# Masking and row maximum of a softmax unit on VectorE: two passes of 512 columns, or four operations of 128

## The chip, the cores and the metric

The kernel runs on 8 cores of one Trainium2 chip (two dies, cores 0 to 3 and 4 to 7). Each core works on its own eighth of the batch, and no core waits for another. The metric is the device time in microseconds of the slowest core. The kernel before takes 409.53 us, the median of three runs (408.69 to 411.59).

## The reference

The input x has 64 graphs of 128 nodes with 512 features, and adj is a 0/1 matrix of 128 x 128 for each graph with ones on the diagonal. All arithmetic is fp32.

```
h   = relu(layernorm(x))
# layer 0, edges attend to nodes, mask = adj transposed
edge = ln(attn(h Wq, h Wk, h Wv, mask=adj^T) + h)
# layer 1, nodes attend to edges, mask = adj
node = ln(h + attn(h Wq2, edge Wek, edge Wev, mask=adj))
out  = x + ln(node + gelu(node W1 + b1) W2 + b2)

attn: 8 heads of 64 columns
scores = q k^T / sqrt(64);  scores = where(mask > 0, scores, -inf)
w = softmax(scores over the last axis);  result = w v
```

Of the softmax, this document is about two steps: putting the mask onto the scores, and taking each row's maximum, which is subtracted ahead of the exponential.

## The kernel before

A core has 8 graphs in two groups of four. For each group the kernel does the attention of layer 0, the "bridge" (normalizing, transposing and projecting the edge features) and the attention of layer 1. The feed-forward part of both groups comes last. The matrix products with 512 columns split each operand into a high and a low part and run three matmuls (high x high, high x low, low x high), so TensorE has a great many of them.

**A softmax unit** is one graph, one layer and every second head: four heads (HU = 4) of 128 x 128 scores, which fill one PSUM bank of 128 partitions x 512 columns. There are 2 groups x 2 layers x 8 = 32 units. Heads 0, 2, 4, 6 make the even unit of a graph and heads 1, 3, 5, 7 the odd one. Each parity has a PSUM bank for scores (ps_scores), a buffer prob in SBUF and a bank for the result.

A unit passes through these lines:

- TensorE, line 1045: 16 matmuls write the scores of a pair of units (8 heads). Before them TensorE waits for the semaphore s_masked, which says that the unit that used the bank before has been read.
- VectorE, line 882 (step "shift"): prob = scores + mask for all four heads at once. The mask of a graph is 128 x 128 in SBUF, 0 or -1e30, and is broadcast over the heads. It increments s_masked.
- VectorE, line 885: peak = the maximum of prob over the last axis, 128 x 4. It increments s_peak.
- VectorE, line 887: prob = prob - peak, peak broadcast over 128 columns. It increments s_shift.
- ScalarE, line 750 (step "exp"): prob = exp(prob * SCALE).
- TensorE, line 1054 (step "pt"): four transposes of prob into PSUM; ScalarE, line 739, copies them to probT.
- TensorE, line 1067 (step "av"): products with the values, with a column of ones that gives the row sums.
- VectorE, lines 895 and 901 (step "norm"): reciprocal of the sums and multiplication with it. GpSimd, line 632, adds h.

After the second unit of a graph VectorE takes layer norm statistics (lines 796 and 798), GpSimd works out the factors, ScalarE applies them (line 756) and TensorE transposes the row (line 970). VectorE also evacuates the value projections with their bias (line 839) and makes the low parts of the feed-forward weights (line 919).

The order on each engine is written out by hand: attention_steps(g) makes one list of steps for a group, every engine walks that list, and takes from it what is its own. Between two units' steps stand "half" steps, each half of a projection tile (six matmuls of 512 columns, line 1001), so that TensorE has work while VectorE and ScalarE are at a unit. The transposes of a unit stand one unit behind its shift. SyncE issues the loads in the order of the same list. It reloads a layer's mask for the second group once s_masked shows that the layer's last unit has been masked.

Of the kernel before, what the change touches and what calls it, by code (L numbers as in the profile page):

```python
# [25 lines left out]
ALU = mybir.AluOpType  # L26
ACT = mybir.ActivationFunctionType
AX = mybir.AxisListType

CORES = 8  # L30
P = 128
# [4 lines left out]
HU = H // 2  # L36
# [6 lines left out]
LN_EPS = 1e-5  # L43
SCALE = HD ** -0.5
MASKED = -1e30
LINE = 128

LAYER_UNITS = 2 * GB
# [277 lines left out]
def wait_alone(eng, sem, value):  # L326

    if value > 0:
        eng.wait_ge(sem, value)
        eng.nop(nofuse=True)  # L330

def build(nc, x, adj_by_layer, w, cols, bias_rows, n2, w1, w2, ffn_cols, ffn_rows, out):
# [10 lines left out]
    with ctx:  # L344
        def sb(name, shape, dt=F32, scope=ctx, align=32):
            return scope.enter_context(nc.sbuf_tensor(name, shape, dt, align_bytes=align))

        def sem(name):
            return ctx.enter_context(nc.semaphore(name))
# [13 lines left out]
        peak, recip = sb("peak", [P, 2, HU]), sb("recip", [P, 2, HU])  # L363
# [9 lines left out]
        with ExitStack() as scope:  # L373
            proj_q2, proj_ek = sb("proj_q2", [P, KT, R], F32, scope, LINE), sb("proj_ek", [P, KT, R], F32, scope, LINE)
            val_ev = sb("val_ev", [P, GB, H, HV], F32, scope)
# [4 lines left out]
            mask = [sb(f"mask{layer}", [P, GB, P], F32, scope) for layer in range(2)]  # L380
        act_hi = [sb(f"act_hi{i}", [P, R], F32R, ctx, LINE) for i in range(2)]
        act_lo = [sb(f"act_lo{i}", [P, R], F32R, ctx, LINE) for i in range(2)]
        w2_end = [sb(f"w2_end_{part}", [P, KT, D], F32R, ctx, LINE) for part in ("hi", "lo")]
        nT_b = [sb(f"nT_b_{part}", [P, KT, R], F32R, ctx, LINE) for part in ("hi", "lo")]
        shift3 = sb("shift3", [P, D])
# [56 lines left out]
        s_adj, s_mask, s_masked = [sem(f"s_adj{layer}") for layer in range(2)], sem("s_mask"), sem("s_masked")  # L442
# [1 line left out]
        s_xfirst = [sem(f"s_xfirst{i}") for i in range(2)]  # L444
        s_hin = [sem(f"s_hin{i}") for i in range(2)]
        s_hagain = sem("s_hagain")
        s_scores, s_peak, s_shift, s_exp = sem("s_scores"), sem("s_peak"), sem("s_shift"), sem("s_exp")
        s_pt, s_pt_evac = sem("s_pt"), sem("s_pt_evac")
        s_av, s_recip, s_norm, s_add = sem("s_av"), sem("s_recip"), sem("s_norm"), sem("s_add")
        s_tile = sem("s_tile")  # L450
# [343 lines left out]
        def _(dve):  # L794
# [48 lines left out]
            def make_mask(run):  # L843
                g, layer = divmod(run, 2)
                wait_alone(dve, s_adj[layer], g * 16 + 16)
                nc.vector.tensor_scalar(mask[layer][:, :, :], mask[layer][:, :, :], 0.0, MASKED,
                                        ALU.is_le, ALU.mult).then_inc(s_mask, 1)
# [23 lines left out]
            for step in steps:  # L871
                if step[0] == "shift":

                    unit = step[1]
                    layer, v = divmod(unit % UNITS, LAYER_UNITS)
                    src = ps_scores[unit % 2][:, :].rearrange("p (j k) -> p j k", j=HU)
                    dst = prob[unit % 2][:, :].rearrange("p (j k) -> p j k", j=HU)
                    dve.wait_ge(s_scores, unit + 1)
                    wait(dve, s_pt, unit - 1)
                    if v == 0:  # L880
                        dve.wait_ge(s_mask, unit // LAYER_UNITS + 1)
                    nc.vector.tensor_tensor(dst, src, mask[layer][:, v // 2, :].unsqueeze(1).broadcast_to([P, HU, P]),  # L882
                                            ALU.add).then_inc(s_masked, 1)
                    dve.wait_ge(s_masked, unit + 1)
                    nc.vector.tensor_reduce(peak[:, unit % 2, :], dst, AX.X, ALU.max).then_inc(s_peak, 1)  # L885
                    dve.wait_ge(s_peak, unit + 1)
                    nc.vector.tensor_tensor(dst, dst, peak[:, unit % 2, :].unsqueeze(2).broadcast_to([P, HU, P]),  # L887
                                            ALU.subtract).then_inc(s_shift, 1)
                elif step[0] == "norm":

                    unit = step[1]
                    run, b, par = unit // LAYER_UNITS, (unit % LAYER_UNITS) // 2, unit % 2
                    src = ps_av[par][:, 0:HU * HV].rearrange("p (j d) -> p j d", d=HV)
# [273 lines left out]
```

## Time and profile before

| | |
|---|---|
| median of 3 runs | 409.53 us |
| lowest and highest | 408.69 and 411.59 us |
| the profiled execution's own time | 408.96 us |
| its span, slowest core (core 2) | 407.0 us |
| spans of all cores | 405.2 to 407.0 us |
| granted clock of the cores | 0.993 to 0.997 |
| TensorE busy | 391.9 us, 96% |
| VectorE busy | 246.1 us, 60% |
| ScalarE busy | 172.4 us, 42% |
| GpSimd busy | 104.8 us, 26% |

The span is the time from the first to the last instruction of a core. PE is TensorE's matmuls, PEld its weight loads (beside the matmuls), DVE is VectorE, ACT ScalarE, POOL GpSimd and SP SyncE. Rows for operations give line, engine, operation, output<-inputs by the program's names, shapes (partitions x elements), the count, the busy time, the mean time of one in ns, and the idle time of the engine just before them with what ended it. The shares are means over the whole span.

### The profile page before, as it was taken

The numbers are of one execution on the slowest core, as the hardware profiler recorded it, in microseconds if no ns is written. First come the engines' busy times: TensorE is split into PE (matmuls) and PEld (weight loads), VectorE is DVE, ScalarE is ACT, GpSimd is POOL, SyncE is SP. The second block draws the span as 40 slices with busy tenths as digits, with TensorE's granted clock in tenths as the row PEclk, the third lists the DMA queues.
The fourth block names the chain that finished last, engine by engine and source line by source line (L and its number), as shares of the span: only waits on it lengthen the run. The fifth ranks groups of instructions, "written<-read, shape, count | busy, mean of one in ns | idle before, by whom it ended". The sixth has DMA issues, their size and how long they took to land.

```text
span 407.0 us, 5866 instructions; the slowest of 8 cores (405.2 to 407.0 us)
## 1 busy us (share of the span) xinstructions
PE 391.9 (96%) x2132; PEld 328.1 (81%) x2132; DVE 246.1 (60%) x429; ACT 172.4 (42%) x306; POOL 104.8 (26%) x157
## 2 busy tenths in 40 slices
PE   7898999999999999999999999999999999999992
PEld 7686888878888888887888887788888888888881
DVE  3726888561566579965467875754972856313165
ACT  3447456635244557766735676432421011111110
POOL 4400033221023223231001233004940119800025
PEclk9999999999999999999999999999999999999997
DMA  8996000130003134261112412326100014000002
GB/s 205 237 256 233 2 27 28 27 103 0 2 26 101 56 105 104 82 185 48 53 52 77 130 54 77 119 64 186 48 1 0 27 52 129 2 0 2 0 0 104
DMA packets 18316, 30.55 MB, mean 75 GB/s; under 512 B 2032, under 2 KB 4080, under 8 KB 18288
## 3 DMA queue, kind: packets, MB, share of 16 engines
q1 hardware_dynamic: 18288, 30.18, 25.5%
q8 instruction: 17, 0.28, 0.3%
q14 instruction: 11, 0.09, 0.1%
HBM read 27.03 MB, written 3.15 MB: 74 GB/s over the span
## 4 chain that ended last, share of the span: by engine, by line
PE 79%; DMA 7%; DVE 6%; ACT 3%; POOL 2%; issue 1%; SPq 0%; POOLq 0%; DVEq 0%
PE bank L1001 45%; PE bank L1010 19%; PE bank L1067 6%; DMA proj_q<-in_w_q 4%; PE bank L1045 4%; PE bank L1054 4%; PE bank L970 2%; DMA h_row<-in_x 2%; ACT row L756 1%; DMA x_row<-in_ffn_w 1%; DVE w_v_lo L822 1%; POOL row L666 1%; ACT w_q_hi L701 1%; DVE peak L885 1%; DVE prob L887 1%
## 5 line engine op out<-in xcount | busy, mean ns | idle before, releaser
L632 POOL TENSOR_TENSOR row<-row,h_row 128x256 f32<-128x256 f32 x32 | 24.0, 749 | 129.2 <-DVE row L901 129.2
L783 ACT ACTIVATE proj_k<-bank,bias_up 128x512 f32<-128x512 f32 x24 | 16.6, 690 | 79.7 <-PE bank L1001 79.7
L1001 PE MATMUL bank<-hT_hi,w_q_hi 128*128 128x512 f32 x96 | 39.6, 413 | 0.7 <-DVE w_q_lo L822 0.4
L926 DVE CAST act_hi<-proj_k 128x512 fp32r<-128x512 f32 x24 | 15.0, 627 | 38.2 <-PE bank L1010 37.8
L1001 PE MATMUL bank<-hT_hi,w_q_lo 128*128 128x512 f32 x96 | 37.7, 393 | 0.0
L1001 PE MATMUL bank<-hT_lo,w_q_hi 128*128 128x512 f32 x96 | 37.4, 390 | 0.0
L750 ACT ACTIVATE prob<-prob 128x512 f32<-128x512 f32 x32 | 20.1, 629 | 32.3 <-DVE prob L887 32.3
L739 ACT ACTIVATE probT<-bank 128x512 f32<-128x512 f32 x32 | 19.1, 596 | 26.4 <-PE bank L1054 26.3
L882 DVE TENSOR_TENSOR prob<-bank,mask 128x512 f32<-128x512 f32 x32 | 21.9, 684 | 3.3 <-PE bank L1045 3.1
L658 POOL TENSOR_SCALAR var_out<-mv_out 128x1 f32<-128x1 f32 x8 | 5.1, 638 | 72.2 <-DVE mv_out L946 72.2
L887 DVE TENSOR_TENSOR prob<-prob,peak 128x512 f32<-128x512 f32 x32 | 22.4, 700 | 1.1
L928 DVE TENSOR_TENSOR act_lo<-proj_k,act_hi 128x512 fp32r<-128x512 f32 x24 | 22.4, 935 | 0.8
L885 DVE TENSOR_REDUCE peak<-prob 128x4 f32<-128x512 f32 x32 | 22.0, 686 | 1.1
L1001 PEld LDWEIGHTS bank<-hT_hi,w_q_hi 128*128 128x128 f32 x96 | 18.1, 188 | 5.2 <-POOL w_q_lo L606 1.2
L1001 PEld LDWEIGHTS bank<-hT_hi,w_q_lo 128*128 128x128 f32 x96 | 18.0, 188 | 4.1
L895 DVE RECIPROCAL recip<-bank 128x4 f32<-128x4 f32 x32 | 5.6, 174 | 25.7 <-PE bank L1067 25.6
L1001 PE MATMUL bank<-hT_hi,w_k_hi 128*128 128x512 f32 x48 | 19.5, 406 | 1.3 <-ACT proj_k L715 1.3
L1054 PE MATMUL bank<-ident,prob 128*128 128x128 f32 x128 | 20.2, 280 | 0.4 <-ACT prob L750 0.3
L1001 PEld LDWEIGHTS bank<-hT_lo,w_q_hi 128*128 128x128 f32 x96 | 18.1, 189 | 3.1
L1001 PE MATMUL bank<-hT_hi,w_k_lo 128*128 128x512 f32 x48 | 18.9, 393 | 0.0
L1001 PE MATMUL bank<-hT_lo,w_k_hi 128*128 128x512 f32 x48 | 18.7, 390 | 0.0
L1067 PEld LDWEIGHTS bank<-val_ev,probT 128*128 128x128 f32 x128 | 16.8, 191 | 1.3
(192 smaller groups left out, 1050.7 us busy)
## 6 DMA issues: line engine op xcount, KB each, us to landing
x_row<-in_ffn_w SPq DMA_DIRECT2D x32, 256.0 KB, 2.7
h_row<-in_x SPq DMA_DIRECT2D x18, 256.0 KB, 2.6
val_v<-in_x SPq DMA_DIRECT2D x8, 256.0 KB, 4.1
x_row<-in_x SPq DMA_DIRECT2D x6, 256.0 KB, 4.3
proj_q<-in_w_v SPq DMA_DIRECT2D x4, 256.0 KB, 7.0
proj_ek<-in_w_q SPq DMA_DIRECT2D x1, 1024.0 KB, 10.6
val_ev<-in_w_k SPq DMA_DIRECT2D x1, 1024.0 KB, 15.3
proj_q<-in_w_q SPq DMA_DIRECT2D x1, 1024.0 KB, 17.3
```

Source lines behind the costliest of these rows:

```text
L632: nc.gpsimd.tensor_tensor(dst, dst, parity_heads(h_row[b % 2][:, :], par), ALU.add).then_inc(s_add, 1)
L739: nc.scalar.activation(probT[:, :], ps_probT[:, :], ACT.Copy).then_inc(s_pt_evac, 1)
L750: nc.scalar.activation(prob[unit % 2][:, :], prob[unit % 2][:, :], ACT.Exp, scale=SCALE).then_inc(s_exp, 1)
L783: nc.scalar.activation(act_f(f), ps_tile[n % 2][:, :], ACT.Gelu, bias=bias_up[:, t:t + 1]).then_inc(s_gelu, 1)
L882: nc.vector.tensor_tensor(dst, src, mask[layer][:, v // 2, :].unsqueeze(1).broadcast_to([P, HU, P]), ALU.add).then_inc(s_masked, 1)
L885: nc.vector.tensor_reduce(peak[:, unit % 2, :], dst, AX.X, ALU.max).then_inc(s_peak, 1)
L887: nc.vector.tensor_tensor(dst, dst, peak[:, unit % 2, :].unsqueeze(2).broadcast_to([P, HU, P]), ALU.subtract).then_inc(s_shift, 1)
L928: nc.vector.tensor_tensor(lo, act_f(f), hi.bitcast(F32), ALU.subtract).then_inc(s_act, 1)
L1001: last = nc.tensor.matmul(ps_tile[n % 2][:, :], lhsT, rhs, start=(k == 0 and i == 0), stop=(k == KT - 1 and i == 2))
L1010: mm = nc.tensor.matmul(ps_down[b][:, :], a[:, b * P:(b + 1) * P], c[t], start=(start and i == 0), stop=(stop and i == 2))
L1054: last = nc.tensor.transpose(ps_probT[:, j * P:(j + 1) * P], prob[unit % 2][:, j * P:(j + 1) * P], ident[:, :])
L1067: last = nc.tensor.matmul(ps_av[par][:, j * HV:(j + 1) * HV], probT[:, j * P:(j + 1) * P], (val_ev if layer else val_v)[:, b, 2 * j + par, ...
```

## The change

In the step "shift", the addition over four heads and the maximum over four heads are replaced by four operations tensor_tensor_reduce, one for each head. Each reads a head's 128 columns of scores from PSUM and the mask from SBUF, writes scores + mask (times 1.0) to prob, and writes the maximum of what it wrote, started from -3e38, to one column of peak. There is no wait between the four. The last one increments s_masked, and the subtraction waits for that. The semaphore s_peak is gone. Nothing else changes: the subtraction, the step lists and all other engines are as before.

```diff
 MASKED = -1e30
+LOWEST = -3e38
...
-        s_scores, s_peak, s_shift, s_exp = sem("s_scores"), sem("s_peak"), sem("s_shift"), sem("s_exp")
+        s_scores, s_shift, s_exp = sem("s_scores"), sem("s_shift"), sem("s_exp")
...
                     if v == 0:
                         dve.wait_ge(s_mask, unit // LAYER_UNITS + 1)
-                    nc.vector.tensor_tensor(dst, src, mask[layer][:, v // 2, :].unsqueeze(1).broadcast_to([P, HU, P]),
-                                            ALU.add).then_inc(s_masked, 1)
+                    for j in range(HU):
+                        masked = nc.vector.tensor_tensor_reduce(dst[:, j, :], src[:, j, :], mask[layer][:, v // 2, :], 1.0, LOWEST,
+                                                                ALU.add, ALU.max, peak[:, unit % 2, j:j + 1])
+                    masked.then_inc(s_masked, 1)
                     dve.wait_ge(s_masked, unit + 1)
-                    nc.vector.tensor_reduce(peak[:, unit % 2, :], dst, AX.X, ALU.max).then_inc(s_peak, 1)
-                    dve.wait_ge(s_peak, unit + 1)
                     nc.vector.tensor_tensor(dst, dst, peak[:, unit % 2, :].unsqueeze(2).broadcast_to([P, HU, P]),
                                             ALU.subtract).then_inc(s_shift, 1)
```

## Rows read from the trace of the kernel before

**Rows 1.** The page: busy time by engine, and the chain that ended last.

```profile
PE 391.9 (96%) x2132; PEld 328.1 (81%) x2132; DVE 246.1 (60%) x429; ACT 172.4 (42%) x306; POOL 104.8 (26%) x157
...
PE 79%; DMA 7%; DVE 6%; ACT 3%; POOL 2%; issue 1%; SPq 0%; POOLq 0%; DVEq 0%
```

**Rows 2.** Windows of the attention stretch, core 2: length, then busy us by engine.

```profile
core 2: us, PE busy (x) PEld busy (x) DVE busy (x) ACT busy (x) POOL busy (x), PEclk, DMA share, GB/s
42.00:90.00 48.00, 47.93 (x305) 41.02 (x306) 35.77 (x71) 25.78 (x48) 12.46 (x26) 1.00 0.14 40
90.00:154.00 64.00, 64.00 (x405) 54.65 (x404) 36.26 (x70) 30.23 (x49) 12.78 (x27) 1.00 0.16 46
154.00:165.00 11.00, 10.89 (x77) 9.59 (x76) 10.29 (x21) 7.79 (x14) 3.23 (x6) 1.00 0.42 107
165.00:210.00 45.00, 44.23 (x256) 36.98 (x255) 29.32 (x56) 27.76 (x59) 6.46 (x13) 1.00 0.29 82
210.00:243.00 33.00, 32.69 (x215) 28.23 (x214) 24.73 (x49) 21.06 (x35) 7.78 (x15) 1.00 0.33 95
sum 201.00, PE 199.74 PEld 170.47 DVE 136.37 ACT 112.62 POOL 42.70; mean PE 39.95 PEld 34.09 DVE 27.27 ACT 22.52 POOL 8.54
```

**Rows 3.** Waits of TensorE from 42 to 243 us: total us, times, longest.

```profile
PE bank L970 <- ACT row L756: 0.8, 1, 0.8
PE bank L1054 <- ACT prob L750: 0.3, 1, 0.3
```

**Rows 4.** The page's groups: the two passes that go, and the subtraction.

```profile
L882 DVE TENSOR_TENSOR prob<-bank,mask 128x512 f32<-128x512 f32 x32 | 21.9, 684 | 3.3 <-PE bank L1045 3.1
...
L887 DVE TENSOR_TENSOR prob<-prob,peak 128x512 f32<-128x512 f32 x32 | 22.4, 700 | 1.1
...
L885 DVE TENSOR_REDUCE peak<-prob 128x4 f32<-128x512 f32 x32 | 22.0, 686 | 1.1
```

**Rows 5.** VectorE's timeline at unit 3: start us, length us, instruction.

```profile
53.88 0.43 DVE L901 TENSOR_TENSOR row<-bank,recip 128x256 f32<-128x256 f32 x1
54.22 0.68 DVE L882 TENSOR_TENSOR prob<-bank,mask 128x512 f32<-128x512 f32 x1
54.94 0.69 DVE L885 TENSOR_REDUCE peak<-prob 128x4 f32<-128x512 f32 x1
55.66 0.69 DVE L887 TENSOR_TENSOR prob<-prob,peak 128x512 f32<-128x512 f32 x1
56.27 0.69 DVE L796 BATCH_NORM_STATS2 st_row<-row 128x6 f32<-128x512 f32 x1
```

**Rows 6.** VectorE's groups by form: its shortest instructions.

```profile
L895 DVE RECIPROCAL recip<-bank 128x4 f32<-128x4 f32 x32 | 5.6, 174 | 25.7 <-PE bank L1067 25.6
...
L798 DVE BATCH_NORM_AGGREGATE mv_row<-st_row 128x2 f32<-128x6 f32 x16 | 2.9, 182 | 1.7
...
L849 DVE MEMSET val_v<- 128x32 f32 x1 | 0.1, 85 | 0.8 <-PEq L1157 0.8
```

**Rows 7.** Timelines: exponential and transposes of units 0, 20 and 24.

```profile
44.58 0.63 ACT L750 ACTIVATE prob<-prob 128x512 f32<-128x512 f32 x1 [2.05 <-DVE prob L887]
...
45.41 0.60 PE L1054 MATMUL bank<-ident,prob 128*128 128x128 f32 x4
...
162.48 0.63 ACT L750 ACTIVATE prob<-prob 128x512 f32<-128x512 f32 x1 [0.24 <-DVE prob L887]
...
163.17 0.66 PE L1054 MATMUL bank<-ident,prob 128*128 128x128 f32 x4
...
207.87 0.64 ACT L750 ACTIVATE prob<-prob 128x512 f32<-128x512 f32 x1 [4.58 <-DVE prob L887]
...
208.57 0.65 PE L1054 MATMUL bank<-ident,prob 128*128 128x128 f32 x4
```

**Rows 8.** Timeline: unit 19's mask addition, and the next pair's scores.

```profile
155.60 0.68 DVE L882 TENSOR_TENSOR prob<-bank,mask 128x512 f32<-128x512 f32 x1
...
157.60 1.26 PE L1045 MATMUL bank<-proj_k,proj_q 64*128 64x128 f32 x16
```

## The prediction

> **What bounds the kernel now.** I read the engine totals first, then the attention stretch by windows, then TensorE's waits, then the three VectorE passes and what stands behind them. The totals give TensorE 391.9 of 407.0 us and VectorE 246.1; the chain that ended last is 79% TensorE and 6% VectorE [rows 1]. The changed code runs only from 42 to 243 us. There TensorE is busy 199.74 of 201 us at a granted clock of 1.00, and its whole idle time is 1.26 us; VectorE is busy 136.37 us, 68%, but 10.29 of 11 us in the densest window, 154 to 165 [rows 2]. Of TensorE's idle time in this stretch one wait, 0.3 us for an exponential, lies behind the changed passes; the other, 0.8 us, is for a layer norm's rescaling [rows 3]. So the attention part is bound by TensorE, and a softmax unit's VectorE time matters only through how late its exponential ends.
>
> **What the change removes.** Each of the 32 units loses the 512-wide mask addition (684 ns) and the maximum (686 ns) [rows 4]. What counts is the time from the start of the addition to the start of the subtraction: 54.22 to 55.66, 1.44 us, of which 0.04 us at each step is the semaphore wait [rows 5]. The subtraction itself stays.
>
> **What it adds.** Four 128-wide operations with one PSUM and one SBUF input, each with a maximum written per partition. No such operation is in the trace, so I bound it.
> The main part: without a wait between them, a 256-wide VectorE operation is followed after 0.34 us (53.88 to 54.22) and a 512-wide one after 0.61 us (55.66 to 56.27) [rows 5]. The slope is 0.27 us per 256 columns, so 128 columns give 0.34 - 0.135 = 0.205 us per step; waited for in full, the 256-wide one's 0.43 less 0.135 is 0.29 us.
> The maximum's output: below, it costs nothing (it leaves with the pass). Above, it is a small instruction of its own with full length, such as the reciprocal or the moments' aggregate, 0.17 to 0.18 us; the shortest VectorE row of all is a memset, 0.085 us [rows 6]. I take the memset, as the row nearest to an instruction that reads no tensor and writes little.
> Below: 3 x 0.205 + 0.29 + 0.04 for the wait = 0.95 us, that is 0.49 us less than 1.44. Above: 4 x (0.29 + 0.18) + 0.04 = 1.92 us, 0.48 us more. My value: 4 x (0.205 + 0.085) + 0.085 for the last one to finish + 0.04 = 1.29 us, 0.15 us less per unit, 4.8 us of VectorE time over 32 units.
> That the output costs an instruction at all is what the Trainium skill says (VectorE: DVE Perf Modes, section on two Vector instructions with no wait between them): an operation that writes out its accumulator is two instructions, the second without inputs. No row here shows one. Left out, my sum would be 0.95 us; with it, 1.29 us.
> The two passes take 684 and 686 ns for 512 columns [rows 4], the 256-wide operation 0.43 us [rows 5], so about a quarter of a wide pass is a fixed cost that four narrow ones pay four times. A second rule of the skill goes further in this: the same page (section on the TRN2 errata) has that cost paid per instruction, 58 cycles plus one per column from SBUF and 120 plus one per column from PSUM, and advises tiles of at least 512 elements. As an estimate from that page the two passes cost (632 + 570)/0.96 = 1.25 us and the four with their read-outs 4 x (248 + 59)/0.96 = 1.28 us: nothing won. The maximum, which reads SBUF, measures 686 ns against that estimate's 594, so the trace does not bear the figure out, and my sum keeps to the rows.
>
> **Where the 0.15 us goes.** The exponential starts 0.03 us behind the subtraction, and TensorE transposes its result. I take as slack the time from an exponential's end to its transpose. It is never below 0.06 us, so that is the hand-over itself. Two of the 32 units stand at that floor behind VectorE: unit 20 (exponential 162.48 + 0.63, transpose 163.17) and unit 24 (207.87 + 0.64, transpose 208.57); unit 0 has 0.14 us above it (44.58 + 0.63, 45.41) [rows 7]. Only unit 20 makes TensorE itself wait, and this is the 0.3 us of [rows 3]; unit 24's predecessor matmuls end about then. Two more units at the floor, 28 and 30, are held by ScalarE's own queue and not by the subtraction. So at best a gain of 0.2 to 0.3 us; for the other 31 units VectorE's time saved is idle time gained, and costed at nothing. Its cover is TensorE's own matmuls; were TensorE ever short of them, each unit would gain its 0.15 us, 4.8 us in all.
> VectorE gets free earlier for what is queued behind: normalization, statistics, the evacuation of value tiles, low parts of prepared weights. Of the 1.26 us of idle TensorE time, the 0.8 us wait for the rescaled row [rows 3] stands behind norm, GpSimd's addition and statistics, not behind a shift, so I give it nothing.
>
> **The release that moves the other way.** s_masked came with the end of the addition, 0.68 us after its start; now it comes with the last of the four, at about 1.25 us (0.91 to 1.9 by the bounds). The next pair's score matmuls wait for it because it frees the PSUM bank. The tightest case is unit 19: addition at 155.60 + 0.68, scores at 157.60 [rows 8], 1.32 us later; the smallest of the fifteen such gaps that I read is 1.27 us. A release 0.57 us later leaves 0.7 us, and even the upper bound is 1.22 us later and still in time. Costed at nothing, covered by the transposes and half a tile's matmuls in front of the scores. Nothing new stands queued behind the wait for s_masked on VectorE: the wait for s_peak is gone, its place is taken. SyncE's mask reload also waits for s_masked, and it is used a layer later.
>
> **Sum.** The profiled execution took 408.96 us with a span of 407.0, so 1.96 us lie around the span; it is 0.57 us below the median of 409.53. Less 0.25 us for unit 20: 408.7 against 408.96, which is **409.3** against the median.
>
> **Rivals.**
> *The cover holds: no change.* 0.83, my forecast. For it: the whole TensorE idle time of the stretch [rows 2]. The low end is all of that idle time gone, 409.53 - 1.26 = 408.3, which is also why a gain of over 1% (4.1 us) is nearly excluded; I leave 0.03 for it. The high end is my upper bound of 0.48 us more per unit. I took it against the slack of every unit above the floor: nine lie under 0.48 us (units 20, 24, 0, 18, 1, 17, 3, 19, 4 with 0, 0, 0.14, 0.23, 0.29, 0.33, 0.34, 0.34, 0.39; first and last in time are in [rows 7]). The sum is 9 x 0.48 - 2.06 = 2.3 us, and since VectorE has no idle time between units 19 and 20 the second carries both delays, 0.5 us more: 2.8, or 412.3.
> *Slower: the per-head operation is dear.* One mechanism: the exponential's end on ScalarE slips past TensorE's turn for the transpose, first at units 20, 24 and 0, and then TensorE idles. It costs over 1% once the unit is 0.69 us longer than now (ten units under 0.69 us: 10 x 0.69 - 2.66 = 4.2 us), that is at 2.13 us or about 0.53 us per head. For it: 4 to 8 instructions take the place of 2, and an operation that folds two inputs, a scale and a running maximum may run slower per column than any row here. If each column took twice as long, a head would cost 0.205 + 0.13 + 0.18 = 0.52 us and more with waits inside; at 1.0 us per unit extra the sum is about 7.7 us, 417. The Trainium skill's rule (VectorE: DVE Perf Modes, rules for kernel authors) goes this way: don't fuse for speed, keep the number of operations low. Against it: my upper bound, made of full lengths, reaches only 0.47 us per head. 0.14.
> *The saving is not there at all, or less.* If the read-outs eat it, the unit stays at 1.4 us: 409.5. This is inside the first case.
> *The later release of the score bank becomes the wait.* It decides from a last release 1.27 us later than now, at a unit cost near 1.95 us, and before that the slower exponential would already show; inside the second case.
>
> **Numbers.** What a measurement of this kernel can tell from no change is about 1%, 4.1 us. Predicted 409.3. The range runs from 408.0 (all the idle time of the stretch gone, and a little spread of the median) to 413.0 (the upper bound and 0.7 us towards the dear operation), and leaves out most of the second case. Faster by over 1% 0.03, within 1% 0.83, slower by over 1% 0.14.
>
> **What would show it.** A head's step of 0.29 us (0.205 without a read-out) and 1.29 us from the first of the four to the subtraction; VectorE busy some 241 us or below, depending on how overlapping rows are counted; TensorE's idle time between 42 and 243 us within 0.5 us of 1.26; the wait of the transposes for the exponential gone or smaller; scores never waiting for the masked release. I am wrong if a head costs over 0.5 us, if TensorE waits for the exponential in several units, or if the span falls by more than 1.3 us.

## The result, and the profile after

The changed kernel takes 408.50 us (median of 20 runs) against 409.38 us for the kernel before, a ratio of 0.9976 with a 95% interval of 0.9964 to 0.9987: about 1.0 us less. Ratios and their intervals leave out the few executions in which a die ran at a lower granted clock and took some per cent longer. By the bound of 1% this is no change, as forecast; the range of 408.0 to 413.0 holds it. But the step is four times the 0.25 us that the sum gave, and most of it does not come from where the sum put it.

First the page of the changed kernel, beside [rows 1]: busy time by engine, the two groups that replace the two passes of [rows 4], and the subtraction (the read-out's row is from the groups by form).

```profile
PE 391.9 (97%) x2132; PEld 329.1 (81%) x2132; DVE 234.2 (58%) x621; ACT 172.7 (43%) x306; POOL 105.4 (26%) x157
...
L884 DVE CUSTOM_DVE_ANT_0 prob<-bank,mask 128x128 f32<-128x128 f32 x128 | 29.4, 286 | 4.3 <-PE bank L1046 4.3
L888 DVE TENSOR_TENSOR prob<-prob,peak 128x512 f32<-128x512 f32 x32 | 23.6, 738 | 1.1
L884 DVE DVE_READ_ACCUMULATOR2_ANT peak<- 128x1 f32 x128 | 10.6, 83 | 0.0
```

TensorE's busy time is the same to the tenth. VectorE has 11.9 us less, although it has 192 instructions more. The read-out of the maximum is an instruction of its own, 83 ns, as the Trainium skill says (VectorE: DVE Perf Modes, section on two Vector instructions with no wait between them). What it costs is in the timeline of unit 3, core 0 (start us, length us):

```profile
53.77 0.28 DVE L884 CUSTOM_DVE_ANT_0 prob<-bank,mask 128x128 f32<-128x128 f32 x1
53.98 0.08 DVE L884 DVE_READ_ACCUMULATOR2_ANT peak<- 128x1 f32 x1
53.98 0.29 DVE L884 CUSTOM_DVE_ANT_0 prob<-bank,mask 128x128 f32<-128x128 f32 x1
54.19 0.09 DVE L884 DVE_READ_ACCUMULATOR2_ANT peak<- 128x1 f32 x1
54.19 0.29 DVE L884 CUSTOM_DVE_ANT_0 prob<-bank,mask 128x128 f32<-128x128 f32 x1
54.40 0.08 DVE L884 DVE_READ_ACCUMULATOR2_ANT peak<- 128x1 f32 x1
54.40 0.29 DVE L884 CUSTOM_DVE_ANT_0 prob<-bank,mask 128x128 f32<-128x128 f32 x1
54.61 0.08 DVE L884 DVE_READ_ACCUMULATOR2_ANT peak<- 128x1 f32 x1
54.73 0.69 DVE L888 TENSOR_TENSOR prob<-prob,peak 128x512 f32<-128x512 f32 x1
```

A head steps on after 0.21 us, and its read-out starts at the same instant as the next head's pass. From the first head to the subtraction it is 0.96 us, where [rows 5] have 1.44.

TensorE's waits from 42 to 243 us and the windows, core 0, stand beside [rows 3] and [rows 2]:

```profile
PE bank L1055 <- ACT prob L751: 0.9, 2, 0.6
PE bank L971 <- ACT row L757: 0.8, 1, 0.8
```

```profile
154.00:165.00 11.00, 11.00 (x81) 9.77 (x81) 8.99 (x39) 7.17 (x13) 3.23 (x6) 1.00 0.44 121
165.00:210.00 45.00, 44.22 (x253) 37.01 (x253) 28.22 (x79) 28.34 (x60) 6.48 (x13) 1.00 0.34 86
210.00:243.00 33.00, 32.13 (x213) 27.68 (x212) 21.64 (x84) 20.31 (x35) 7.97 (x16) 1.00 0.32 84
sum 201.00, PE 199.26 PEld 170.14 DVE 123.71 ACT 112.29 POOL 43.17; mean PE 39.85 PEld 34.03 DVE 24.74 ACT 22.46 POOL 8.63
```

In the densest window the idle time of TensorE is gone: 11.00 of 11.00 us on every core, where it was 10.89 or 10.90. What waits for exponentials remains after 210 us, and those exponentials are late in ScalarE's own queue (units 28 and 30). Its size says nothing of the change, as it differs from core to core: 0.2 to 0.8 us in all before, 0.2 to 1.1 us after. No score matmul waits for s_masked.

**Where the microsecond is.** Spans differ by more than the effect, because the start does: on the eight cores the first scores begin between 39.2 and 41.0 us before and between 39.4 and 40.6 after. So I split each core's span at fixed instructions, from the views of single lines (first and last start). Core 0 before, then core 0 after:

```profile
L1045 PE MATMUL bank<-proj_k,proj_q x128: 272/272/373, 39.7 to 166.1; 64*128 64x128 f32 x128
L1067 PE MATMUL bank<-val_v,probT x128: 217/275/276, 46.0 to 178.8; 128*128 128x65 f32 x128
L962 DVE SCALAR_TENSOR_TENSOR row<-row,rstd_out,val_v x2: 750/750/750, 399.9 to 401.8; 128x512 f32<-128x512 f32 x2
```

```profile
L1046 PE MATMUL bank<-proj_k,proj_q x128: 272/272/373, 40.6 to 166.7; 64*128 64x128 f32 x128
L1068 PE MATMUL bank<-val_v,probT x128: 217/275/275, 46.8 to 179.4; 128*128 128x65 f32 x128
L963 DVE SCALAR_TENSOR_TENSOR row<-row,rstd_out,val_v x2: 751/752/752, 400.6 to 402.5; 128x512 f32<-128x512 f32 x2
```

A is from the first scores to the last value product of the third run of units (178.8 - 39.7 = 139.1, and 138.8 after), and holds units 0 to 23. B is from the first scores to the last transpose of a unit. C is from there to the last matmul of the feed-forward part, D from there to the start of VectorE's last operation, E from there to the end of the span (406.0 - 401.8 = 4.2, and 405.9 - 402.5 = 3.4 after). Medians of eight cores, us:

| kernel | A | B | C | D | E |
|---|---|---|---|---|---|
| before | 139.1 | 202.7 | 155.1 | 4.1 | 4.2 |
| changed | 138.8 | 202.6 | 155.1 | 4.1 | 3.4 |
| e4_four_adds | 138.8 | 202.4 | 155.2 | 4.1 | 3.3 |
| e7_fill64 | 138.9 | 202.7 | 158.3 | 4.1 | 3.3 |
| e8_after_fill64 | 138.6 | 201.8 | 158.3 | 4.1 | 4.2 |
| e9_fill128 | 139.0 | 202.7 | 158.3 | 4.1 | 4.2 |
| e5_long | 143.3 | 208.0 | 158.3 | 4.1 | 4.2 |
| e11_fill64_last | 139.1 | 202.9 | 155.1 | 4.1 | 3.3 |
| e13_place | 138.9 | 202.9 | 158.3 | 4.1 | 4.2 |
| e12_nomax | 138.8 | 202.3 | 155.1 | 4.5 | 3.3 |
| e10_waits | 138.9 | 202.5 | 155.1 | 4.1 | 3.4 |

The table is made of rounded figures and good to 0.1 us. From the unrounded starts E is 4.22 us before and 3.33 after, so what is called 0.8 us below is nearer to 0.9. A and E differ by 0.2 us or less between the cores of nearly every kernel (one core of the changed kernel has 139.1 in A, one of e13 has 4.4 in E), so 0.3 and 0.8 us are clear in them; B varies by over 1 us from core to core in one kernel, and decides nothing here. The change gives 0.3 us in A, as predicted, and 0.8 us in E, after VectorE's last operation, where no changed line runs. How much of the 0.3 us is left at the end of B, one profiled execution can't tell: the medians are 202.7 and 202.6, and 202.3 to 202.5 in three other kernels with a shorter unit (e4, e12, e10).

What stands in E is the last store. The transfers from 403.5 us to the end, core 0, before and then after:

```profile
q1 hardware_dynamic: 135, 0.24, 26.6%
q14 instruction: 1, 0.01, 0.8%
```

```profile
q1 hardware_dynamic: 144, 0.26, 27.9%
```

Before, one 8 KB packet of instructions (q14) goes out while the store's own packets (q1) are on their way: it starts at 404.21 us and takes 0.34. After, there is no such fetch: on all eight cores before, and on none after. The store itself, from issue to landing (the last figure, in us), core 0 before and then after:

```profile
out<-row SPq DMA_DIRECT2D x1, 256.0 KB, 3.0
```

```profile
out<-row SPq DMA_DIRECT2D x1, 256.0 KB, 2.0
```

A store reports its landing in 16 parts. Before, 15 of them are in by 404.62 us and the last one comes at 405.56; after, all 16 come between 405.20 and 405.38. The program ends when the last is in, so the fetch costs time by holding up a part of the last store, and nothing waits for the instructions themselves. All eight cores agree: 2.9 to 3.0 us before, 2.0 to 2.2 after. Why only one part is late was not shown; that it shares a DMA engine with the fetch is a guess. VectorE's program has grown by 192 instructions (5,866 profiled instructions before, 6,058 after). This gave a theory that has nothing to do with softmax.

### The profile page after: what moved, and what is told of

The parts are those of the page before. It is cut to its first block, busy times and chain, and to the rows that moved or that the text cites. A ratio compares the mean times of both kernels' runs of the same rounds, so it can differ in the third digit from the quotient of the medians.

```text
span 405.9 us, 6058 instructions; the slowest of 8 cores (403.9 to 405.9 us)
## 1 busy us (share of the span) xinstructions
PE 391.9 (97%) x2132; PEld 329.1 (81%) x2132; DVE 234.2 (58%) x621; ACT 172.7 (43%) x306; POOL 105.4 (26%) x157
## 4 chain that ended last, share of the span: by engine, by line
PE 85%; DMA 4%; POOL 3%; DVE 3%; ACT 2%; issue 1%; SPq 1%; POOLq 0%; DVEq 0%
PE bank L1002 50%; PE bank L1011 19%; PE bank L1068 6%; PE bank L1046 4%; PE bank L1055 4%; DMA proj_ek<-in_w_q 3%; PE bank L971 2%; DMA x_row<-in_ffn_w 1%; ACT row L757 1%; POOL w_q_lo L607 1%; POOL row L667 1%; POOL ln_row L596 1%; POOL var_out L659 0%; SPq L513 0%; ACT w_q_hi L702 0%
## 5 line engine op out<-in xcount | busy, mean ns | idle before, releaser
L884 DVE CUSTOM_DVE_ANT_0 prob<-bank,mask 128x128 f32<-128x128 f32 x128 | 29.4, 286 | 4.3 <-PE bank L1046 4.3
L888 DVE TENSOR_TENSOR prob<-prob,peak 128x512 f32<-128x512 f32 x32 | 23.6, 738 | 1.1
L1068 PEld LDWEIGHTS bank<-val_v,probT 128*128 128x128 f32 x128 | 16.8, 191 | 1.3
```

What stands on the lines that cost most here:

```text
L884: masked = nc.vector.tensor_tensor_reduce(dst[:, j, :], src[:, j, :], mask[layer][:, v // 2, :], 1.0, LOWEST, ALU.add, ALU.max, peak[:, un ...
L1068: last = nc.tensor.matmul(ps_av[par][:, j * HV:(j + 1) * HV], probT[:, j * P:(j + 1) * P], (val_ev if layer else val_v)[:, b, 2 * j + par, ...
```

## The experiments

### e1, e2 and e3: empty instructions

```diff
                     nc.vector.tensor_tensor(lo, act_f(f), hi.bitcast(F32), ALU.subtract).then_inc(s_act, 1)
+                    for _ in range(6):      # 4 in e2; 2 in e3, on the changed kernel
+                        dve.nop(nofuse=True)
```

> The kernel before, with 192 empty VectorE instructions (6 behind each of the 32 splits of the feed-forward part, where VectorE has idle time): as many instructions as the change adds to VectorE's program (6 per unit, 32 units). No arithmetic is changed. Theory A, the length of VectorE's program: before fetches 8 KB of instructions after its last store has landed, at 404.4 us on core 0, and the changed kernel does not; so here too the time from the start of the last group of matmuls to the end falls from 8.8 to 7.9 us, and the run is 0.8 us (0.2%) shorter than before, with the attention part as before (139.1 us from the first scores to the last value product of the third run of units). Theory B, the fused passes make the whole gain: nothing changes, 8.8 us and a ratio of 1.000.

> The kernel before, with 128 empty VectorE instructions in the same places (4 behind each split), which is 8 KB, one fetch of instructions. Theory A (what counts is where the program's end falls within a fetched block, not how long it is): the end falls where it fell before, the late fetch stays, 8.8 us from the last group of matmuls to the end, ratio 1.000. Theory C (any added instructions shorten the end): 7.9 us and 0.998.

> The changed kernel, with 64 empty VectorE instructions in the feed-forward part (2 behind each split). With the change's own 192 these are 256, two fetches of 8 KB. Theory A: the late fetch comes back, the end takes 8.8 us instead of 7.9, and only the attention's gain is left: 0.3 us, a ratio of 0.999 to before. Theory B: the gain of the change stays, 0.998.

Measured: e1 1.0000 (0.9986 to 1.0013), e2 1.0008 (0.9991 to 1.0025), e3 0.9968 (0.9946 to 0.9990); A, C and E as in the kernel each was made from. This tests nothing: the page of e1 counts as many instructions as the page before, and e3 as many as the changed kernel.

```profile
span 408.0 us, 5866 instructions; the slowest of 8 cores (404.9 to 408.0 us)
```

The fetches say the same. The pages count q14's packets, here of the kernel before and then of the changed one:

```profile
q14 instruction: 11, 0.09, 0.1%
```

```profile
q14 instruction: 12, 0.10, 0.1%
```

e1 and e2 have 11 as well and e3 has 12, where each should have had one more. An empty instruction that carries no wait did not reach the program. So e1 and e2 are two more measurements of the kernel before, and e3 one of the changed kernel. The expectation of e1 puts the fetch behind the landing of the last store; by the rows above it goes out among the store's packets.

### e4: four additions, no maximum

```diff
-                    nc.vector.tensor_tensor(dst, src, mask[...].broadcast_to([P, HU, P]), ALU.add).then_inc(s_masked, 1)
+                    for j in range(HU):
+                        masked = nc.vector.tensor_tensor(dst[:, j, :], src[:, j, :], mask[layer][:, v // 2, :], ALU.add)
+                    masked.then_inc(s_masked, 1)
...
-                    nc.vector.tensor_reduce(peak[:, unit % 2, :], dst, AX.X, ALU.max).then_inc(s_peak, 1)
-                    dve.wait_ge(s_peak, unit + 1)
```

> Four plain mask additions of 128 columns, one per head, and no row maximum at all (the subtraction subtracts zeros), with 64 + 32 minus nothing empty instructions so that VectorE's program is 128 instructions longer than before (96 additions more, 32 maxima fewer, 64 empty ones). It shows what the written maximum costs. If the read-out is hidden behind the next head's pass: from the first addition to the subtraction 0.95 us, as with the fused operation (0.96). If it costs its 0.085 us each: 0.62 to 0.7 us. The late fetch stays by theory A, so the run is 0.3 us shorter than before: 0.999.

(Left out of the diff: peak is set to zero once, and the empty instructions.) Measured: 0.9978 (0.9963 to 0.9993). At unit 3:

```profile
52.60 0.88 DVE L885 TENSOR_TENSOR prob<-bank,mask 128x128 f32<-128x128 f32 x4
53.51 0.69 DVE L888 TENSOR_TENSOR prob<-prob,peak 128x512 f32<-128x512 f32 x1
```

From the first addition to the subtraction it is 0.91 us, against 0.96 with the maximum. Folding and reading out four maxima costs 0.05 us per unit in all: only the last read-out shows. A falls to 138.8 as with the change. The empty instructions having dropped out, the program is 96 - 32 = 64 instructions longer than before (two more for zeroing), half a block as the changed one is, and E is 3.3 us: with no fused operation in it.

### e7, e8 and e9: memsets instead

```diff
+        filler = sb("filler", [P, 128], mybir.dt.uint8)
         st_out, mv_out = sb("st_out", [P, 2, 6]), sb("mv_out", [P, 2, 2])
...
                     nc.vector.tensor_tensor(lo, act_f(f), hi.bitcast(F32), ALU.subtract).then_inc(s_act, 1)
+                    for i in range(2):      # 4 in e9; e8 is the changed kernel with 2
+                        nc.vector.memset(filler[:, 2 * f + i:2 * f + i + 1], 0)
```

> The kernel before, with 64 memsets of one column behind the splits of the feed-forward part (2 each; they write a byte that nobody reads). The empty instructions of the first three runs did not reach the program (its instruction count stayed), so this is the first run that really moves the end of VectorE's program. Theory A (the program's end against the fetched blocks of 8 KB, 128 instructions): before and the change differ by 192, which is 64 more than a whole block, so 64 alone must give the short end: 3.4 us from VectorE's last operation to the end instead of 4.2, no fetch there, run 0.8 us shorter (0.998), attention as before (139.1 us). Theory B (the fused passes make it): 4.2 us and 1.000.

> The changed kernel with the same 64 memsets: 256 instructions more than before, two whole blocks. Theory A: the fetch at the end comes back, 4.2 us; the attention keeps 138.8 us; run 0.3 us shorter than before, 0.999. Theory B: 3.4 us and 0.998 as the changed kernel.

> The kernel before with 128 memsets (4 behind each split), one whole block more. Theory A: the end stays at 4.2 us with its fetch, 1.000. Theory C (a longer program is enough): 3.4 us, 0.998.

Measured: e7 1.0047 (1.0023 to 1.0071), e8 1.0051 (1.0032 to 1.0071), e9 1.0067 (1.0042 to 1.0093). Theory A's E came out in all three, on every core to 0.1 us: 3.3, 4.2 and 4.2 us. So did the block: q14 has 11 packets in e7, 12 in e9 and 13 in e8, against 11 before and 12 in the changed kernel, one more for each 128 instructions added. In e8, the changed kernel with all its softmax gain, the late fetch is back; its transfers from 405 us to the end, core 0:

```profile
q1 hardware_dynamic: 324, 0.57, 32.7%
q14 instruction: 1, 0.01, 0.4%
```

The last store takes 2.9 to 3.0 us in e8 and e9, on every core, and 2.0 to 2.1 us in e7. Rival B would have kept 3.4 there, rival C would have shortened e9. But all three are slower than expected by the same 3.2 us, in C, where nobody had expected anything.

### e11 and e13: why the feed-forward part became slower

e11 is e7 with the tile (64 bytes, as many as are used) allocated behind all others; e13 is the kernel before with the unused tile alone, where e7 has it.

```diff
         shift3 = sb("shift3", [P, D])
+        filler = sb("filler", [P, 64], mybir.dt.uint8)      # e11
```

> The kernel before with the 64 memsets of e7_fill64, their tile allocated behind all others, so that no other tile's address moves. In e7_fill64, e8_after_fill64, e9_fill128 and e5_long the feed-forward part took 158.3 us instead of 155.1 whatever the number of memsets was. Theory P (the 128 bytes of the tile, allocated in front of others, moved their addresses): 155.1 us here, with the short end of 3.4 us, ratio 0.998. Theory M (the memsets themselves, behind each split, cost it): 158.3 us again, 1.005.

> The kernel before, with the unused tile of 128 bytes allocated in front of the output statistics as in e7_fill64, and no memset. Theory P: 158.3 us of feed-forward part, end 4.2 us, 1.008. Theory M: as before, 1.000.

Measured: e11 0.9972 (0.9949 to 0.9995), C 155.1; e13 1.0079 (1.0053 to 1.0105), C 158.3. The 128 bytes cost 3.2 us, and the memsets nothing. TensorE has one wait in C, of 0.7 to 0.8 us, in both as in the kernel before; what differs is the time per matmul. The window from 360 to 380 us, core 0, of the kernel before and then of e13:

```profile
360.00:380.00 20.00, 20.00 (x90) 16.54 (x89) 4.75 (x9) 2.76 (x4) 0.00 (x0) 1.00 0.00 1
```

```profile
360.00:380.00 20.00, 20.00 (x87) 16.11 (x87) 4.48 (x8) 2.06 (x3) 0.00 (x0) 1.00 0.00 1
```

In the same 20 us, at the same granted clock, 90 matmuls against 87. From start to start a matmul took 227 ns there, and 228 to 239 in e13. In A the misplaced tile goes the other way: 138.9 in e13, with nothing else changed, against 139.1. So A is compared here only between kernels with the tiles at the same place.

e11 is also the cleanest test of theory A. It keeps both old passes, its A is that of the kernel before (139.1), its E is 3.3 (its last store takes 2.0 to 2.1 us), and its ratio is that of the changed kernel: 64 memsets of one byte per partition are worth as much as the fused passes, as far as intervals of 0.1 to 0.2% each way can tell.

### e12: no maximum at all

```diff
-                    nc.vector.tensor_reduce(peak[:, unit % 2, :], dst, AX.X, ALU.max).then_inc(s_peak, 1)
-                    dve.wait_ge(s_peak, unit + 1)
```

> The kernel before without the row maximum (the subtraction subtracts zeros), so that a unit is 0.72 us shorter up to its subtraction, half as much again as the change's 0.48, with 32 memsets in the last tile, so that VectorE's program is as long as before but for two instructions. Theory S (TensorE had one wait for a late exponential to give): the attention's first part takes 138.8 us as with the change, no more; feed-forward part 155.1; the end 4.2 us or, if the two instructions cross the block's edge, 3.4. Ratio 0.999 (or 0.997). Rival V (a shorter unit always shortens the run): 0.72/0.48 x what the change gave in the attention, 0.45 us there.

(Left out of the diff: peak is set to zero once, and 32 memsets in a tile behind all others make up for the maxima.) Measured: 0.9967 (0.9939 to 0.9994). From the addition to the subtraction it is 0.71 us instead of 1.44, and A is 138.8 again. Half as much again taken off the unit gives nothing: TensorE had one such wait to lose.

The program is two instructions longer than before, and D + E is 7.8 us instead of 8.3. The late fetch is still there, on all eight cores, but earlier: it starts within 0.2 us of the issue of the last store and ahead of its packets, where it starts 1.5 to 1.6 us behind the issue in the kernel before. The store then takes 2.0 to 2.2 us. This separates the fetch from its effect: what costs the 0.8 us is the meeting with the store. In D, VectorE stands idle for 0.89 us ahead of its last operation on core 0, against 0.52 in the kernel before; that this too is the edge of the block is likely and not shown.

### e10: a wait between the heads

```diff
                                                                 ALU.add, ALU.max, peak[:, unit % 2, j:j + 1])
+                        if j < HU - 1:
+                            masked.then_inc(s_head, 1)
+                            dve.wait_ge(s_head, (HU - 1) * unit + j + 1)
```

> The changed kernel with a semaphore wait between one head and the next, so that pass, read-out and wait follow each other. It shows what the overlap is worth that the trace shows between a read-out and the next head's pass. By the rows of the changed kernel a waited head takes 0.29 + 0.083 or less, and 0.04 for the wait: a unit of 1.3 to 1.6 us up to its subtraction instead of 0.96. Theory S: up to 1.44 us the attention is as in the kernel before (139.1 us or less), ratio 0.998 to 1.000.

Measured: 0.9972 (0.9949 to 0.9995). Unit 3 again:

```profile
52.61 0.28 DVE L884 CUSTOM_DVE_ANT_0 prob<-bank,mask 128x128 f32<-128x128 f32 x1
52.81 0.08 DVE L884 DVE_READ_ACCUMULATOR2_ANT peak<- 128x1 f32 x1
52.93 0.29 DVE L884 CUSTOM_DVE_ANT_0 prob<-bank,mask 128x128 f32<-128x128 f32 x1
...
53.93 0.69 DVE L891 TENSOR_TENSOR prob<-prob,peak 128x512 f32<-128x512 f32 x1
```

A waited head takes 0.32 to 0.33 us instead of 0.21, and the unit 1.32 us. The wait costs 0.12 us per head, and 0.36 us per unit. A is 138.9: with a unit only 0.12 us shorter than before, 0.2 of the 0.3 us are already there.

### e5: a unit made longer

```diff
+                    nc.vector.tensor_reduce(spare[:, unit % 2, :], dst, AX.X, ALU.max)
                     nc.vector.tensor_reduce(peak[:, unit % 2, :], dst, AX.X, ALU.max).then_inc(s_peak, 1)
```

> The kernel before with the row maximum taken twice (once into a spare tile), so that a unit takes 0.61 us longer up to its subtraction, and 96 of the memsets, so that the program is one whole block longer. It tests the price list of slack in the prediction. Theory S (each unit pays what it is late beyond its slack over the floor of 0.06 us): ten units under 0.61 us, 10 x 0.61 - 2.66 = 3.4 us, and 0.6 more because VectorE has no idle time between units 19 and 20: 3.4 to 4.0 us, ratio 1.009, nearly all of it before 243 us, with TensorE waiting for exponentials. Rival T (VectorE's delays pile up behind its other work, 68% busy): much more, up to 32 x 0.61 = 19.5 us. Rival U (lateness shifts slack from unit to unit, so that one wait pays for the next units too): under 2 us.

(Left out of the diff: the tile spare, 32 bytes, and the misplaced tile with 96 memsets.) Measured: 1.0221 (1.0192 to 1.0251). It has the misplaced tile too, so it stands against e9, measured beside it: 419.01 to 412.51 us, which is 6.5 us between medians of only 5 and 6 runs, and 208.0 to 202.7 in B of the profiled executions, 5.3 us. Of these, 4.3 us lie in A. TensorE's waits for exponentials from 38 to 250 us, core 0, of e5 and then of e9:

```profile
PE bank L1059 <- ACT prob L752: 4.6, 10, 1.1
```

```profile
PE bank L1057 <- ACT prob L751: 0.7, 2, 0.4
```

Ten waits instead of two. That TensorE pays for late exponentials holds, and rivals T (19.5 us) and U (under 2) fall. The size doesn't hold: 5.3 us (6.5 by the medians) against the 3.4 to 4.0 of the list of slacks. One reason may be that delays pass on from unit to unit: VectorE is busy 10.58 of 11 us from 154 to 165 us, and the list let only unit 20 carry a neighbour's delay. This is argued, not shown; which units pay the rest was not separated. The tile spare moves other tiles by 32 bytes, and what that does alone was not run.

## Why the prediction was right or wrong

- **The bound.** TensorE bounds the attention, and the forecast of no change over 1% rests on that. Right: of 201 us TensorE is busy 199.2 to 199.7 us before on the eight cores [rows 2], and 199.1 to 200.0 after; taking 0.48, 0.53 or 0.73 us off a unit gives the same 138.8 in A.
- **The gain in the attention.** 0.2 to 0.3 us at unit 20 [rows 7]: 0.3 us in A. The place is right. On core 2 the transposes of unit 19 and, behind them, of unit 20 (at 163.17 in [rows 7]) start 4.38 us apart before and 4.11 after, which is the median of the eight cores too. Unit 19 before, then units 19 and 20 after:

```profile
158.79 0.66 PE L1054 MATMUL bank<-ident,prob 128*128 128x128 f32 x4
```

```profile
158.11 0.66 PE L1055 MATMUL bank<-ident,prob 128*128 128x128 f32 x4
...
162.22 0.60 PE L1055 MATMUL bank<-ident,prob 128*128 128x128 f32 x4
```

  The size came out by luck, because it was read from the wrong row. The wait of 0.3 us of [rows 3] is not at unit 20 but at unit 30, which the prediction itself gives to ScalarE's queue:

```profile
237.61 0.66 PE L1054 MATMUL bank<-ident,prob 128*128 128x128 f32 x4 [0.26 <-ACT prob L750]
```

  At unit 20 TensorE's idle time is 0.11 us, all that the window from 154 to 165 us has [rows 2]; the rest of the 0.27 us lies in rows that count as busy. Idle time alone would have forecast 0.1 us.
- **The cost of a head.** The term that was mis-sized: 0.29 us taken, 0.21 measured; the unit 1.29 against 0.96 us, so 0.48 us saved and not 0.15. My main part (0.205 us, from the slope of [rows 5]) was right and my read-out (0.085 us, from [rows 6]) had the right length, 83 ns; what failed is that I added it. It runs beside the next head's pass. The measured unit sits on the lower bound of 0.95 us, the value I set aside. With a wait behind each head (e10) it is 1.32 us.
- **VectorE's busy time.** Predicted some 241 us or below, measured 234.2, for the same reason.
- **The estimate from cycle counts.** What the Trainium skill (VectorE: DVE Perf Modes, section on the TRN2 errata) gives per instruction made it 1.28 us for the four, an estimate, and nothing won. By the trace, 0.96 against 1.44, it does not hold for instructions without a wait between them.
- **The later release of the score bank.** The last head ends 0.92 us after the first one's start, instead of 0.68, and no score matmul waits. Costed at nothing, right.
- **The sum.** 0.25 us predicted, 1.0 us measured (0.5 to 1.5 by the interval). Wrong by a term that it did not have: the 0.8 us at the end. I counted what the new instructions cost in time and not the length that they give the program, although the page of before shows a queue of instruction fetches; one of them met the last store. 0.3 + 0.8 = 1.1 us (1.2 unrounded) is what the two stages give together. That the time stayed in the range is in part luck: a cost of this kind can go either way, and e13's 3.2 us would have used most of the room up to 413.0.
- **The slower rival.** Its price list was tested by e5 and is a quarter to a third too low (3.4 to 4.0 against 5.3 us). A unit 0.61 us longer already costs 5.3 us, over 1%, where the list had 1% only from 0.69 us; in proportion the point would lie near 0.5 us, an estimate from this one run.

## What to carry to other kernels

Four narrow operations without waits between them can beat two wide passes over the same data, since only the step counts (0.21 us for 128 columns) and a read-out of 83 ns hides behind the next pass; a wait between them takes 0.12 us each time. Before a gain of a few tenths of a percent is put down to an edit, split the span at fixed instructions: a changed instruction count or a moved tile can be worth as much as the edit, of either sign. Take the price of a wait from start to start of the instructions around it (0.27 us at unit 20): idle time can show less (0.11 us). A table of slacks tells well which units will wait when an engine gets slower, and too little of how long.

## What the runs showed of the hardware

- **The end of the program.**
- **A tile's place.** An unused tile of 128 bytes in front of others made the feed-forward part 3.2 us longer, by slower matmuls at a granted clock of 1.00 (87 instead of 90 in 20 us). It moved every tile allocated behind it; which operand's address matters was not tried.
- **A collision that the change made.** In the changed kernel two of 32 subtractions, both their inputs in SBUF, take 1.25 and 1.26 us instead of 0.69, starting 0.03 us behind GpSimd's addition. From the timeline of the changed kernel, core 0:

```profile
151.72 0.75 POOL L633 TENSOR_TENSOR row<-row,h_row 128x256 f32<-128x256 f32 x1
151.75 1.26 DVE L888 TENSOR_TENSOR prob<-prob,peak 128x512 f32<-128x512 f32 x1
```

  In the kernel before, the maximum ran beside that addition at its usual 0.69 us; it has one tensor input. Only the last 0.23 us of the addition fell on the subtraction, which took 0.78. The Trainium skill has this rule (SBUF — State Buffer, section on who interferes with whom): a VectorE instruction with two SBUF inputs contends with a GpSimd instruction that reads SBUF, and one with a single SBUF input, outside the 2-port perf modes, does not. The trace agrees, at 0.57 us for an overlap with 0.75 us of GpSimd's work. It cost nothing in A, where the slack was larger.
